# Products of values in two halves, around the second block of scores

### Which function is being tuned?

```python
qkv = (x @ W_qkv + b_qkv).reshape(B, S, 3, H, hd)          # H = 16, hd = 8, S = 256
q, k, v = (qkv[:, :, 0], qkv[:, :, 1], qkv[:, :, 2])
attn = jnp.einsum('bqhd,bkhd->bhqk', q, k) / jnp.sqrt(jnp.asarray(hd, x.dtype))
attn = jax.nn.softmax(attn, axis=-1)
attn_out = jnp.einsum('bhqk,bkhd->bqhd', attn, v).reshape(B, S, D)
...
expert_out = jnp.einsum('bsd,edf->bsef', x, W_experts) + b_experts
moe_out = jnp.einsum('bsef,bse->bsf', expert_out, combine)
return attn_out + moe_out
```

### Which lines change?

`attend` gets the half of the keys as an argument. The products with the first half of the keys stay where they were, with all their waits; those with the second half are issued behind the second block of scores, ahead of the experts' matmul. They add to the same bank, and the signal that the product is done comes behind them. The number of matmuls is the same.

```diff
                 scores_and_maxima(now, new, ahead, 0)
-                attend(now, g)
+                attend(now, g, 0)
                 spare_of_step(now, g)
                 scores_and_maxima(now, new, ahead, 1)
+                attend(now, g, 1)
                 moe_step(now, g)
...
-            def attend(now, g):
+            def attend(now, g, k):
...
-                if g % SETS == 0:
-                    pe.wait_ge(*S["m_v_kept"].at(now, i + 1))
-                if b == 0 and g:
-                    pe.wait_ge(*S["m_quad_kept"].at(now, g // IB))
-                pe.wait_ge(*S["m_exp"].at(now, 4 * (g + 1)))
-                for k in range(HALF):
-                    for h in range(4):
-                        lanes = slice(LANES * h, LANES * (h + 1))
-                        mm = pe.matmul(PS[lanes, 4, b * T:(b + 1) * T], lhsT=m_V[j][:, HALF * b + k, 4 * q + h],
-                                       rhs=m_P[j][:, 4 * (g % 2) + h, k], start=(k == 0), stop=(k == HALF - 1))
-                mm.then_inc(*S["m_pv"].up(now))
+                if k == 0:
+                    if g % SETS == 0:
+                        pe.wait_ge(*S["m_v_kept"].at(now, i + 1))
+                    if b == 0 and g:
+                        pe.wait_ge(*S["m_quad_kept"].at(now, g // IB))
+                    pe.wait_ge(*S["m_exp"].at(now, 4 * (g + 1)))
+                for h in range(4):
+                    lanes = slice(LANES * h, LANES * (h + 1))
+                    mm = pe.matmul(PS[lanes, 4, b * T:(b + 1) * T], lhsT=m_V[j][:, HALF * b + k, 4 * q + h],
+                                   rhs=m_P[j][:, 4 * (g % 2) + h, k], start=(k == 0), stop=(k == HALF - 1))
+                if k == HALF - 1:
+                    mm.then_inc(*S["m_pv"].up(now))
```

More of the change, by code:

```diff
@@ L101 @@
     "m_k_kept": 4, "m_v_made": 4, "m_mxT": 16, "m_v_kept": 4, "m_q_less": 16, "m_scores": 128, "w_made": 2,
-    "m_wT_kept": 1, "m_bias": 4, "m_exp": 128, "m_pv": 32, "m_moe_sum": 128, "m_acc": 4, "m_moe": 32,
+    "m_wT_kept": 1, "m_bias": 4, "m_exp": 128, "m_moe_sum": 128, "m_acc": 4, "m_pv": 32, "m_moe": 32,
     "m_quad_kept": 16, "m_heads": 13, "m_attention": 13, "var_made": 24, "a_kn": 4, "a_e": 4, "a_den": 4, "a_L":
```

### What does the profiler show before the change?

One profiled execution on the slowest core, in us unless ns is written; L12 is line 12 of the kernel. 1 busy time (PEld: TensorE's weight loads), 2 busy tenths in 40 slices (PEclk: granted clock), 3 DMA queues, 4 the chain that ended last, 5 costly groups with the idle time before them and its releaser, 6 DMA issues.

```text
span 1633.2 us, 30173 instructions
## 1 busy us (share of the span) xinstructions
PE 1368.2 (84%) x11984; PEld 967.1 (59%) x11984; DVE 1240.1 (76%) x2497; ACT 926.0 (57%) x1831; POOL 328.8 (20%) x277
## 2 busy tenths in 40 slices
PE   4487899999988777998964969999999779789886
PEld 2446677777766454544444557777777565445443
DVE  0776799999885765777667679999998766667776
ACT  3544577777755354554463627777776455356543
POOL 0030453232331210000000314442424212100000
PEclk9797999999998797999986969999999888889998
DMA  9900111111100000000000001110100000000000
GB/s 300 278 26 1 39 56 37 37 40 30 31 21 1 10 1 0 2 2 1 1 26 1 1 7 52 43 46 28 46 26 25 17 1 1 1 1 2 1 1 27
DMA packets 79066, 51.84 MB, mean 32 GB/s; under 512 B 5968, under 2 KB 76521, under 8 KB 78672
## 3 DMA queue, kind: packets, MB, share of 16 engines
q1 hardware_dynamic: 74832, 41.82, 8.6%
q0 software_dynamic: 4096, 8.11, 1.8%
HBM read 19.20 MB, written 31.00 MB: 31 GB/s over the span
## 4 chain that ended last, share of the span: by engine, by line
PE 63%; DVE 30%; ACT 3%; issue 2%; SPq 1%; DMA 0%; DVEq 0%; ACTq 0%
PE PS L1073 8%; PE PS L804 8%; DVE arena L1857 5%; DVE xs L2001 4%; PE PS L1115 4%; PE PS L763 3%; PE PS L747 3%; PE PS L791 3%; DVE xs L1548 2%; PE PS L498 2%; DVE stats L1530 2%; PE PS L812 2%; PE PS L843 2%; DVE arena L1660 2%; DVE arena L1658 2%
## 5 line engine op out<-in xcount | busy, mean ns | idle before, releaser
L1469 ACT ACTIVATE arena<-PS 128x512 f32<-128x512 f32 x256 | 138.6, 594 | 150.1 <-PE PS L1073 150.1
L2001 DVE TENSOR_REDUCE xs<-PS 128x4 f32<-128x1024 f32 x128 | 156.0, 1224 | 73.1 <-PE PS L1062 73.1
L1073 PE MATMUL PS<-arena 32*128 32x256 f32 x1024 | 146.2, 403 | 27.4 <-DVE xs L2001 25.6
L1062 PE MATMUL PS<-arena 32*128 32x256 f32 x1024 | 143.7, 421 | 13.1 <-DVE xs L2001 10.2
L2168 POOL TENSOR_SCALAR arena<-arena 128x512 f32<-128x512 f32 x56 | 83.2, 1486 | 321.3 <-ACT arena L1332 321.3
L1073 PEld LDWEIGHTS PS<-arena 32*128 32x128 f32 x1024 | 92.8, 186 | 87.9 <-issue 83.0
L804 PE MATMUL PS<-arena 128*128 128x128 f32 (+1 forms) x1024 | 127.9, 278 | 12.7 <-DVE arena L1857 12.7
L804 PEld LDWEIGHTS PS<-arena 128*128 128x128 f32 x1024 | 119.1, 191 | 24.8 <-DVE arena L1857 24.6
L1857 DVE TENSOR_TENSOR arena<-PS,consts 128x1024 f32<-128x1024 f32 x64 | 78.4, 1225 | 40.2 <-PE PS L791 40.2
L1336 ACT ACTIVATE arena<-arena 128x512 f32<-128x512 f32 x64 | 40.3, 630 | 110.1 <-POOL arena L2168 89.9
L1062 PEld LDWEIGHTS PS<-arena 32*128 32x128 f32 x1024 | 86.4, 195 | 17.9 <-issue 13.7
(11 more groups left out here) (268 smaller groups left out, 3569.0 us busy)
## 6 DMA issues: line engine op xcount, KB each, us to landing
sent<-zero SPq DMA_DIRECT2D x8, 1024.0 KB, 10.3
made<-zero SPq DMA_DIRECT2D x8, 1024.0 KB, 10.4
made<-arena SPq DMA_DIRECT2D x60, 128.0 KB, 1.8
arena<-sent SPq DMA_DIRECT2D x52, 128.0 KB, 2.1
weights<-w_pack SPq DMA_DIRECT2D x1, 3592.0 KB, 11.5
x_in<-x SPq DMA_DIRECT2D x8, 256.0 KB, 6.2
out<-xs SPq DMA_DIRECT2D x8, 256.0 KB, 2.4
consts<-const_pack SPq DMA_DIRECT2D x1, 1320.0 KB, 13.3
```

Source lines behind the costliest of these rows:

```text
L1062: mm = pe.matmul(max_banks(2 * m + part)[:, h % 2, t * T:(t + 1) * T], lhsT=m_Q[j][lanes, q, at:at + P], rhs=m_K[j][lanes, q, b * T:(b + 1 ...
L1073: mm = pe.matmul(PS[:, h, k * T:(k + 1) * T], lhsT=m_K[j][lanes, q, at:at + P], rhs=m_Q[j][lanes, q, b * T:(b + 1) * T], start=True, stop= ...
L1469: act.activation(m_P[i % 2][:, 4 * (g % 2) + h].rearrange("p k t -> p (k t)"), PS[:, h, :], ACT.Exp, scale=float(SD) ** -0.5).then_inc(*S[ ...
L2001: v.tensor_reduce(mx.rearrange("p t h -> p h t"), max_banks(s).rearrange("p h (t k) -> p h t k", k=T), AX.X, ALU.max, negate=True).then_in ...
```

### How fast was the old version?

| | before |
|---|---|
| median of three runs | 1634.47 us (1633.54 to 1635.11) |
| the profiled execution's own time | 1635.28 us |
| its span | 1633.2 us |
| mean granted clock of TensorE | 0.922 |
| busy: TensorE / VectorE / ScalarE | 84% / 76% / 57% |
| chain that ended last: TensorE / VectorE / ScalarE | 63% / 30% / 3% |

### What happened to the run time?

Change in run time: +0.89%.

The changed kernel takes 1649.54 us (1648.56 to 1650.98), the kernel before in the same runs 1634.79 us: the ratio is 1.0089, with a 95% interval of 1.0072 to 1.0107. The profiled execution took 1649.51 us, its span is 1647.7 us, 14.5 more than before, and the mean granted clock is 0.923 (0.922 before).

A forecast was written before the change was run, and what follows sets the result against it. Alternating score blocks and VectorE reductions, then the loop through VectorE's sums, set the pace: at best 3.8 us less (1630.6), mostly eaten by that loop, plus 2 us at four value projections, gives 1636 us, 8 in 10 between 1629 and 1645.

The forecast's parts named there:

- the gain in the first gap: Between first and second block of scores in a last-stage step: at best 0.06 us less a step, 3.8 us in all.
- a loop through VectorE's sums: From one second block through experts' matmul, weighted sums and reduction to the next: 5.19 to 5.34 us, eating most gain.
- the term for the places where work stands in series behind those sums: Four places where values are projected wait for the weighted sums, half a microsecond later each: 2 us.
- The way to a slower kernel that the prediction named: Tile-shape change costs 0.3 us, not 0.1; loop becomes 5.44 us, 0.16 us times 64 adds 10 us: 1644.7 us.

### Why was the prediction wrong?

The prediction was next to no change, 1636 us between 1629 and 1645; the kernel takes 1649.54 us.

What held: it took the gain in the first gap to be small, since the reduction ends that gap nearly as late as the products did; the half step from the first block of scores to the second went from 2.67 to 2.62 us. It foresaw that the moved half, ahead of the experts' matmul, closes a loop through VectorE's sums of 5.19 to 5.34 us a step. Measured are 5.32 us against 5.28, and the half of the products takes 0.57 us, within the 0.50 to 0.65 assumed. With the split kept in the 24 steps of 32 that are not special, the kernel takes 1635.57 us, not to be told from before (ratio 0.9997, 0.9982 to 1.0011), though by the trace the stage is about 1 us longer in each of the two rounds.

The step that failed is the term for the places where work stands in series behind those sums. The prediction let the projection of values wait for them at four places, half a microsecond each, 2 us. Measured are 2.4 us at each of four item boundaries, 9.6 us in all, and with the products whole again in just these steps (six of 32) the kernel falls from 1649.54 to 1638.98 us. This is the main cause. It has two parts:

- The step with the projection of values is 0.39 us longer, which is the half microsecond of the prediction. In the step behind it the sums begin 0.43 us later, and with them the normalisation of an item, the next reduction and the next block, for which the prediction had nothing. Together that is 0.8 to 0.9 us a boundary.
- TensorE's wait ahead of the next block grows from 1.33 to 2.11 us, and behind it the granted clock falls to 1.2 GHz: the block takes 1.76 us and not 1.08, the experts' matmul up to 1.59 and not 1.13. That is 1.5 us a boundary, 6 us in all, and the prediction had no term for it. Where the same wait did not bring the clock down, in the trace of a kernel with another order of two copies on ScalarE, the three steps around a boundary took 20.11 or 20.12 us, and 21.68 where it did. Three more matmuls put into the wait keep the clock up at all four boundaries and make the kernel 6.5 us faster (1643.05 us); with the same matmuls five steps earlier the clock still fell at two of four, and the kernel took 1651.41 us. As it did not fall at the two others, a part of the 6.5 us may come from the shift in time and not from the filled wait.

The second miss is smaller. The signal that a quad is finished moved behind the second block with the second half of the products. ScalarE works in order, and its copy of the quad stands ahead of the copy of the values of item 1, for which the experts' matmul of step 5 waits: 1.13 us a round, 2.3 us in all. With the two copies exchanged this step falls from 6.90 to 5.44 us, and the kernel to a median of 1646.44 us (1640.48 to 1647.72). The Trainium skill, "TensorE: Matmul & The Clock Gate", section "Architectural detail: the array is 16× 32×32, not 1× 128×128", calls ScalarE's queue strictly first in, first out; the trace agrees, with the values' copy at 1486.51 us right behind the quad's at 1486.01, although the values had been made by 1484.3.

The way to a slower kernel that the prediction named, 0.16 us more in every step by a further change of tile shape, is not what happened: a regular step is 0.04 us longer, and the half of the products takes 0.07 us more than half of the 1.00 us that all took.

What stays open is what decides whether the clock falls. In four traces with the wait of 2.11 us left as it is (the changed kernel, the values copied first in two traces, the matmuls added elsewhere: four boundaries each, 16 in all) it fell at 8. With a wait of 1.33 us it fell at none of 12, and with the wait filled at none of 4.

### What carries over to other kernels?

Moving work from one gap of a loop into another is priced by what stands in series behind the second gap, and not in the regular step alone: look up the few steps where other work (a projection, a normalisation, a copy in an engine's fixed order) waits for the signal that is now later. Where such a wait of TensorE grows, as here from 1.33 to 2.11 us, ask for the granted clock behind it too. Split in the regular steps alone, the products here cost and brought nothing that the times can tell (1635.57 us).

### What was not expected of the hardware?

TensorE's granted clock went from 2.4 to 1.2 GHz around the end of a single wait of 2.11 us, ahead of which it had been busy for 4.99 of 5.00 us, and stayed low for about 3 to 4 us. The same wait in the same program does not always do it: with ScalarE's copy of the values ahead of its copy of the quad it fell at one of four boundaries, and in a second trace of that kernel at the same one. The Trainium skill, "TensorE: Matmul & The Clock Gate", section "Part 1: The HAM clock gate", says that the number of matmuls at the low clock at a kernel's start varies from run to run of one kernel; these two traces do not show that for the falls here. And adding 1.5 us of work to a waiting engine made a kernel faster by 6.5 us.
